# Two float32r parts and paired 64-row halves of TensorE for the attention scores

### What does this kernel compute?

```python
def layernorm(x): return (x - mean(x)) / sqrt(var(x) + 1e-5)
# x: (2, 1024, 256) float32
x = x + 0.5 * moe(layernorm(x), Wg, w1, w2)      # 8 experts, top 2, d_ff 1024
x = x + attention(layernorm(x), Wq, Wk, Wv, Wo)
x = x + 0.5 * moe(layernorm(x), Wg, w1, w2)

def attention(x, Wq, Wk, Wv, Wo):                # 16 heads, 4 key heads, head size 16
    q, k = rope(x @ Wq), rope(x @ Wk)
    v = x @ Wv
    scores = q @ k.T / sqrt(16) + slope[head] * minimum(key - query, 0)
    scores = where(key > query, -inf, scores)
    return (softmax(scores) @ v) @ Wo
```

### What does the change do?

Queries and keys are split into two float32r parts instead of three bf16 parts. A score is now 48 rows of products, two rows for the distance term and, in the second pass only, two rows for the shift: 50 or 52 rows. Even heads lie on partitions 0 to 63 and odd heads on partitions 64 to 127, and the keys stand in both halves. TensorE's order takes, for each unit, a score of an even head, a maximum score of an odd head, a maximum score of an even head and a score of an odd head. Pieces of 256 columns or less take both heads of one parity in one bank, so that one reduce or exponential serves two heads (20 units per parity and group). A mask is two bf16 matmuls of 64 rows, each for 64 columns of a head. Four banks hold maxima in a ring, which the transposes share; three hold scores; one, in place of two, holds the sums. Values and probabilities stay float32, with four buffers of probabilities instead of two. Each group has its own loads and semaphore, and the loads of groups 0 to 2 are issued within project. The loops over groups are unrolled. Project makes one rounding copy and one subtraction for each tensor, where it made two copies and two subtractions.

```diff
-PARTS = 3
-MEETS = [PARTS - s for s in range(PARTS)]
-PROWS = sum(MEETS) * HD
-SHIFT_ROWS, ALIBI_ROWS = 2, 6
-KROWS = PROWS + SHIFT_ROWS + ALIBI_ROWS
-def project(nc, X, x_dram, Wq, Wk, Wv, consts, held, q_dram, k_dram, qt, kt, v_all):
+PARTS = 2
+PROWS = 3 * HD
+ALIBI_ROWS, SHIFT_ROWS = 2, 2
+MROWS = PROWS + ALIBI_ROWS
+KROWS = MROWS + SHIFT_ROWS
+PAIRS = HEADS // 2
+PARITY = 2
+LANES = (0, 64)
...
-        scratch = (q_dram, k_dram)
-        def leave_second(eng, c, i):
-            m = rows[i]
-            eng.wait_ge(s_p1, 2 * c + i + 1)
-            eng.tensor_tensor(parts[i][c % 2][0:m, 2, :, :], rot[i][c % 2][0:m, :, :],
-                              parts[i][c % 2][0:m, 1, :, :], ALU.subtract).then_inc(s_p2[i], 1)
+        fixed = terms[0][0:FIXED, 0:2, :]
+        fixed_hi = terms[0][0:FIXED, 2:4, :].bitcast(F32R)
+        fixed_lo = terms[1][0:PARITY * 2 * PAIRS, :, :].bitcast(F32R)
...
+            sp.wait_ge(s_rounded, 2)
+            for par, lane in enumerate(LANES):
+                rows = slice(par * 2 * PAIRS, (par + 1) * 2 * PAIRS)
+                for row, src in ((PROWS, fixed_hi), (PROWS + 1, fixed_lo)):
+                    sp.dma_start(qt[lane + row:lane + row + 1, :, :].bitcast(F32),
+                                 src[rows].bitcast(F32)).then_inc(s_placed, 16)
+                sp.dma_start(kt[lane + PROWS:lane + KROWS, :, :].bitcast(F32),
+                             fixed_hi[FIXED // 2:FIXED].bitcast(F32)).then_inc(s_placed, 16)
...
+                elif (c + 1) * CHUNK > SEQ:
+                    load_group(sp, q_dram, k_dram, qt, kt, c - 1, loaded)
...
-                if c:
-                    leave_second(pool, c - 1, 0)
-            leave_second(pool, CHUNKS - 1, 0)
...
+def load_group(sp, q_dram, k_dram, qt, kt, n, loaded):
+    b, kv = divmod(n, KV_HEADS)
+    for par, lane in enumerate(LANES):
+        q = slice(par * PAIRS + 2 * kv, par * PAIRS + 2 * kv + 2)
+        sp.dma_start(kt[lane:lane + 2 * HD, n, :].bitcast(F32),
+                     k_dram[b, :, :, :, kv, :].rearrange("e j m t -> (e j m) t")).then_inc(loaded[n], 16)
+        sp.dma_start(kt[lane + 2 * HD:lane + 3 * HD, n, :].bitcast(F32),
+                     k_dram[b, :, :, 0, kv, :].rearrange("e j t -> (e j) t")).then_inc(loaded[n], 16)
+        sp.dma_start(qt[lane:lane + 2 * HD, 2 * n:2 * n + 2, :].bitcast(F32),
+                     q_dram[b, 0, :, :, q, :].rearrange("e j (o h) t -> (e j) o (h t)", o=1).to_broadcast(
+                         [HD, 2, 2 * SEQ])).then_inc(loaded[n], 16)
+        sp.dma_start(qt[lane + 2 * HD:lane + 3 * HD, 2 * n:2 * n + 2, :].bitcast(F32),
+                     q_dram[b, 1, :, :, q, :].rearrange("e j h t -> (e j) h t")).then_inc(loaded[n], 16)
+GROUP_LOADS = 8
+ROUNDS = [(c, j, max(j * P, c * BANK), BANK * (c + 1) - max(j * P, c * BANK))
+          for c in range(2) for j in range((c + 1) * BANK // P)]
+NR = len(ROUNDS)
+EXP_UNITS = [(None,) if 2 * w <= BANK else (0, 1) for _, _, _, w in ROUNDS]
+MAX_PIECES = [(3, 0, BANK), (2, 0, 3 * P), (1, 0, 2 * P), (0, 0, P),
+              (4, 0, BANK), (5, 0, BANK), (6, 0, BANK), (7, 0, BANK),
+              (7, BANK, BANK), (6, BANK, 3 * P), (5, BANK, 2 * P), (4, BANK, P)]
+EACH = [len(u) for u in EXP_UNITS]
+UPTO = [sum(EACH[:r]) for r in range(NR + 1)]
+UNITS = UPTO[NR]
+AHEAD = NR - 5
+MAX_ORDER = list(range(AHEAD, NR)) + list(range(AHEAD))
+TURN_LOW, TURN_HIGH, TURN_SHIFTS = 6, 2, 8
...
+def maxima_of(n, r):
+    return n + (2 if r >= AHEAD else 1)
...
+    RING, SCORES, NPROBS = 4, 3, 4
...
+            load_group(sp, q_dram, k_dram, qt, kt, KV_HEADS - 1, loaded)
+            for n in range(GROUPS):
+                shifts(n)
+                if n + KV_HEADS < GROUPS:
+                    load_group(sp, q_dram, k_dram, qt, kt, n + KV_HEADS, loaded)
...
+            def hide_future(bank, at, w, kind, p, lane, done):
+                for half in range(2):
+                    cols = at + half * P // 2
+                    out = (bank[:, cols:cols + P // 2] if p is not None else
+                           bank[:, 0:2 * w].rearrange("p (h x) -> p h x", h=2)[:, :, cols:cols + P // 2])
+                    ident = masks[lane:lane + P // 2, 4 * P:4 * P + (P // 2 if p is not None else P)]
+                    table = (2 * kind + half) * P
+                    mm = pe.matmul(out, masks[lane:lane + P // 2, table:table + P],
+                                   ident if p is not None else ident.rearrange("p (h x) -> p h x", h=2),
+                                   start=False, stop=True, skip_group_check=True)
+                mm.then_inc(done, 1)
...
+            def max_unit(m, r, x, par):
+                i, k0, w = MAX_PIECES[r]
+                p, lane, use = EXP_UNITS[r][x], LANES[par], USE["max", m, r, x, par]
+                bank = ring[use % RING]
+                if use >= RING:
+                    pe.wait_ge(emptied, use - RING + 1)
+                for at, q in enumerate((p,) if p is not None else (0, 1)):
+                    mm = pe.matmul(bank[:, at * w:(at + 1) * w], qt[lane:lane + MROWS, 2 * m + q, i * P:(i + 1) * P],
+                                   kt[lane:lane + MROWS, m, k0:k0 + w], start=(at == 0), stop=True, skip_group_check=True)
+                if k0 + w == (i + 1) * P:
+                    hide_future(bank, w - P, w, 0, p, lane, filled[par])
+                else:
+                    mm.then_inc(filled[par], 1)
+            def exp_unit(n, r, x, par):
+                c, j, q0, w = ROUNDS[r]
+                p, lane, k = EXP_UNITS[r][x], LANES[par], PARITY * (exp_count(n, r, x) - 1) + par
+                bank = score[k % SCORES]
+                if k >= SCORES:
+                    pe.wait_ge(expd, k - SCORES + 1)
+                keys = kt[lane:lane + KROWS, n, j * P:(j + 1) * P]
+                if p is None:
+                    mm = pe.matmul(bank[:, 0:2 * w].rearrange("p (h x) -> p h x", h=2), keys,
+                                   qt[lane:lane + KROWS, 2 * n:2 * n + 2, q0:q0 + w],
+                                   start=True, stop=True, skip_group_check=True)
+                else:
+                    mm = pe.matmul(bank[:, 0:w], keys, qt[lane:lane + KROWS, 2 * n + p, q0:q0 + w],
+                                   start=True, stop=True, skip_group_check=True)
                 if q0 == j * P:
-                    mm = pe.matmul(score[s % NS][:, 0:P], future[:, :], identb[:, :], start=False,
-                                   stop=True, skip_group_check=True)
-                mm.then_inc(scored, 1)
-            def v_round(n, t):
-                j, q0, w = EXP_PIECES[t]
-                c = q0 // BANK
-                if t == 0:
-                    pe.wait_ge(v_low, n + 1)
-                if t == 2 * (QT_TILES // 2):
-                    pe.wait_ge(v_high, n + 1)
-                if j == 0:
-                    wait(pe, osb_ok, 2 * n + c - 1)
-                pe.wait_ge(expd, STEPS * n + GROUP * (t + 1))
+                    hide_future(bank, 0, w, 1, p, lane, scored[par])
+                else:
+                    mm.then_inc(scored[par], 1)
...
+                for r in range(NR):
+                    m = maxima_of(n, r)
+                    if r == AHEAD and m < GROUPS:
+                        pe.wait_ge(loaded[m], 16 * GROUP_LOADS)
+                    for x in range(EACH[r]):
+                        exp_unit(n, r, x, 0)
+                        if m < GROUPS:
+                            max_unit(m, r, x, 1)
+                            max_unit(m, r, x, 0)
+                        exp_unit(n, r, x, 1)
+                    if r == TURN_HIGH and n:
+                        turn_out(n - 1, 1)
+                    if r == TURN_LOW:
+                        turn_out(n, 0)
+                    if r == TURN_SHIFTS and n + 1 < GROUPS:
+                        turn_shifts(n + 1)
+                    if r == 0 and n:
+                        v_round(n - 1, NR - 2)
+                        v_round(n - 1, NR - 1)
+                    elif r == 4:
+                        v_round(n, 2)
+                        v_round(n, 3)
+                    elif r not in (0, 3, NR - 1):
+                        v_round(n, r - 1)
...
+            def exponentials(n, r, x, par):
+                w, p = ROUNDS[r][3], EXP_UNITS[r][x]
+                k = PARITY * (exp_count(n, r, x) - 1) + par
+                act.wait_ge(scored[par], exp_count(n, r, x))
+                to = probs[r % NPROBS][:, :, 0:w].rearrange("p (h a) q -> p h a q", a=PARITY)
+                if p is None:
+                    act.activation(to[:, :, par, :], score[k % SCORES][:, 0:2 * w].rearrange("p (h q) -> p h q", h=2),
+                                   ACT.Exp).then_inc(expd, 1)
+                else:
+                    act.activation(to[:, p, par, :], score[k % SCORES][:, 0:w], ACT.Exp).then_inc(expd, 1)
...
+            def reduce_unit(m, r, x, par):
+                i, k0, w = MAX_PIECES[r]
```

(162 more changed lines are left out.)

371 lines of the change are left out of this document (118 added, 253 removed).

### Where does the old version spend its time?

The page is one execution under the profiler, slowest core; times in us unless marked ns, Lnnn a source line. Parts: engine busy times, 40 slices in busy tenths (PEclk is TensorE's granted clock), DMA queues, the critical chain, the costliest instruction groups (busy, mean ns, idle before and its releaser), DMA issues. The chain is left out here.

```text
span 1028.7 us, 19429 instructions
## 1 busy us (share of the span) xinstructions
PE 882.4 (86%) x6412; PEld 692.5 (67%) x6412; DVE 579.7 (56%) x1378; ACT 493.4 (48%) x1111; POOL 237.6 (23%) x198
## 2 busy tenths in 40 slices
PE   6289999999956837979999999888729999999994
PEld 6289999999954612433444344327718999999994
DVE  6744445554406868757777777505675444455540
ACT  6144444555413420746756666663715444445540
POOL 0124433344331530000000000000021444333423
PEclk9999999999987956989999999998558999999997
DMA  9215544444227188930000000000731455454414
GB/s 319 99 42 134 129 122 121 115 92 101 49 38 200 52 182 109 117 95 2 0 1 1 0 1 1 1 1 1 239 110 52 111 133 127 122 120 115 91 21 108
DMA packets 60887, 89.35 MB, mean 87 GB/s; under 512 B 8593, under 2 KB 53393, under 8 KB 60241
## 3 DMA queue, kind: packets, MB, share of 16 engines
q1 hardware_dynamic: 45488, 67.87, 24.1%
q0 software_dynamic: 15360, 20.98, 12.3%
HBM read 67.34 MB, written 26.21 MB: 91 GB/s over the span
## 5 line engine op out<-in xcount | busy, mean ns | idle before, releaser
L1355 ACT ACTIVATE a_probs<-a_score 128x512 f32<-128x512 f32 (+3 forms) x384 | 173.9, 490 | 135.6 <-PE a_score L1261 103.6
L1370 DVE TENSOR_REDUCE a_piecemax<-a_mscore 128x1 f32<-128x512 f32 (+3 forms) x384 | 193.4, 551 | 64.3 <-PE a_mscore L1246 32.9
L1242 PE MATMUL a_mscore<-kt,qt 104*128 (+3 forms) x384 | 128.7, 353 | 22.9 <-SPq L1187 16.9
L1258 PE MATMUL a_score<-qt,kt 104*128 (+3 forms) x384 | 127.5, 338 | 17.8 <-ACT a_probs L1355 7.3
L1258 PEld LDWEIGHTS a_score<-qt,kt 104*128 (+1 forms) x384 | 37.1, 97 | 109.3 <-ACT a_probs L1355 54.5
L668 DVE SCALAR_TENSOR_TENSOR hlo_a<-up_a,hhi_a 128x320 fp32r<-128x320 f32 x128 | 62.9, 491 | 75.8 <-ACT hhi_a L510 72.8
L668 DVE SCALAR_TENSOR_TENSOR hlo_b<-up_b,hhi_b 128x320 fp32r<-128x320 f32 x128 | 62.9, 491 | 75.7 <-ACT hhi_b L510 72.7
L322 POOL DMA_INDIRECT accumulated<-ysb_b,row_out_b x40 | 62.8, 1569 | 129.6 <-ACT ysb_b L518 105.0
L322 POOL DMA_INDIRECT accumulated<-ysb_a,row_out_a x40 | 62.6, 1566 | 129.8 <-ACT ysb_a L518 105.4
L433 PE MATMUL down_a<-w2hi_a,hhi_a 128*128 128x256 f32 x320 | 92.2, 288 | 0.0
L433 PE MATMUL down_b<-w2hi_b,hhi_b 128*128 128x256 f32 x320 | 92.2, 288 | 0.0
(11 more groups left out here) (266 smaller groups left out, 1975.7 us busy)
## 6 DMA issues: line engine op xcount, KB each, us to landing
w1raw_a<-in_L_ffn_w SPq DMA_DIRECT2D x8, 1024.0 KB, 6.2
w2raw_a<-in_L_ffn_w SPq DMA_DIRECT2D x8, 1024.0 KB, 5.3
w1raw_b<-in_L_ffn_w SPq DMA_DIRECT2D x8, 1024.0 KB, 6.2
w2raw_b<-in_L_ffn_w SPq DMA_DIRECT2D x8, 1024.0 KB, 5.3
q_parts<-p_parts SPq DMA_DIRECT2D x4, 768.0 KB, 4.1
qt<-q_parts SPq DMA_DIRECT2D x6, 512.0 KB, 21.4
qt<-q_parts SPq DMA_DIRECT2D x6, 384.0 KB, 15.3
X<-in_L_attn_x SPq DMA_DIRECT2D x4, 512.0 KB, 6.5
```

What stands on the lines that cost most here:

```text
L1242: mm = pe.matmul(mscore[m % NM][:, 0:w], qt[:, n * GROUP + hh, i * P:(i + 1) * P], kt[:, n, k0:k0 + w], start=True, stop=True)
L1258: mm = pe.matmul(score[s % NS][:, 0:w], kt[:, n, j * P:(j + 1) * P], qt[:, n * GROUP + hh, q0:q0 + w], start=True, stop=True)
L1355: act.activation(probs[t % 2][hh][:, 0:w], score[s % NS][:, 0:w], ACT.Exp).then_inc(expd, 1)
L1370: dve.tensor_reduce(piecemax[:, hh, t:t + 1], mscore[m % NM][:, 0:MAX_PIECES[t][2]], AX.X, ALU.max, negate=True).then_inc(reduced, 1)
```

### How long did it take before?

| what | before |
|---|---|
| measured time, median of 3 | 1028.14 us |
| the profiled execution's own time | 1030.52 us |
| its span in the trace | 1028.7 us |
| TensorE matmuls busy | 882.4 us (86%) |
| VectorE busy | 579.7 us (56%) |
| ScalarE busy | 493.4 us (48%) |
| GpSimd busy | 237.6 us (23%) |
| mean granted TensorE clock | 0.928 |

### Did it help?

New time over old: 0.9509, so faster.

The changed kernel takes 978.09 us (median of four runs, 974.71 to 980.5), against 1028.37 us for the kernel before in the same comparison: a ratio of 0.9509, with a 95% interval of 0.9477 to 0.954. That is 50.3 us less. The profiled execution has a span of 976.5 us and a mean granted clock of 0.916, against 1028.7 us and 0.928.

What follows compares the result with a forecast made beforehand. TensorE was taken to bound attend before the change and VectorE after it, at about 25 us a group. From 1028 us, 75 for attend and 10 net for loads and fixed rows were subtracted: 943 us, between 908 and 992.

Steps and rivals of the forecast that it cites:

- a kernel whose halves hardly overlap, near 990 us: Attend: if the halves overlap only partly or not at all, more banks and fewer units still save 30 to 45 us.
- That TensorE was the full engine: Attend before the change: TensorE busy 28.7 of 30 us, VectorE 22.1, ScalarE 19.2; a group takes 36 us.
- That float32r costs no rate: TensorE matmuls: float32r streams nearly a column a cycle at 2.4 GHz, one matmul of 256 or 320 columns every 129 ns.
- That VectorE becomes the limit, at 22 us of work and 25 us a group,: Attend after the change: VectorE's 28 wide units, shifts and outputs take 22 us a group, about 25 with gaps.
- That TensorE needs 21 us a group: Attend with halves side by side: scores about 8 us, value products 7.7, masks 4 to 5; some 21 a group.
- That loads and fixed rows give 10 us net: The 16.9 us load wait mostly goes; float32 scratch and fixed-row copies give some back; 10 us net saved.
- The sum: Whole kernel: 1028 us less 75 and less 10 gives 943 us.
- The rival that the clock falls: Attend: TensorE, no longer full, gets half its clock, doubling its 21 us; ends near 1040 us; chance of slower 0.07.
- the 75: Attend: eight groups take 200 us instead of 290, less start and end where pairing helps less; 75 us saved.

### Why was the prediction right in direction and range and wrong in its parts?

The forecast was 943 us, between 908 and 992, and faster; the kernel took 978.09 us. The direction and the range held, but the kernel gained 50.3 us where 85 were forecast. That the range held is in part luck: it was wide enough for a kernel whose halves hardly overlap, near 990 us, and that is not what happened. The main cause of the gain is that the score matmuls of an even and an odd head run side by side on the two 64-row halves of TensorE, with enough banks to keep them going: a group of four heads went from 35.8 to 27.5 us, 58 us over the seven periods between the eight groups. The rest of the 65.2 us that attend gave is mostly one wait for loads. With the scores of even and odd heads all put on one half, and no other edit, a group took 65.8 us and the kernel 1227.74 us; there TensorE was granted half its clock as well, and by my estimate such a group would take 33 to 35 us at the full clock, so that the pairing itself is worth 5 to 7 of the 8.3 us. With the halves in use but three banks for maxima and two for scores, as before, instead of four and three, a group took 32.0 us, which keeps 3.8 of the 8.3. That kernel took 1032.85 us, as slow as the kernel before, because the projections of queries, keys and values took longer, as in the changed kernel, and the clock fell in the last group. The Trainium skill, TensorE: Matmul & The Clock Gate, section Part 3: Packing small matmuls, says that matmuls in different tiles of the array run concurrently; by that rule the trace agrees, with two 512-column matmuls on opposite halves starting 0.02 us apart and the next pair following 0.39 us later, masks included, where the columns of two such matmuls take 0.43 us one after the other.

**That TensorE was the full engine** was right: it was busy 28.7 of 30 us, and the gain of a group lies in its own work. Scores, masks and the waits between them took 25.0 us of a group before and 17.0 us after, while the value products (probabilities times values) and the transposes took 10.7 and 10.5.

**That float32r costs no rate** held for the streamed columns: a masked pair of 512 columns takes 0.39 us and one of 384 takes 0.33, and 128 columns at 2.4 GHz are 0.05. It did not hold for loading the weights: one load for a score took 0.10 us before, in bf16, and takes 0.19 in float32r.

**That VectorE becomes the limit, at 22 us of work and 25 us a group,** was wrong. It is busy 24.5 of the 27.5 us, which looks like it, but with half of its columns left out, a group still took 27.5 us. It limits only the opening of the attention stage (attend), where maxima run alone: there the same cut saved 7.8 us.

**That TensorE needs 21 us a group** was the step that failed. The changed kernel's timeline, cut at the value products, adds up to 27.5 us: 9.1 us of value products (I had 7.7, because I read a batch of 1.07 us as 640 columns, where the trace has 512; such a batch holds the engine 0.99 us, and a group took 9.5 us already before), 1.4 us of transposes, which I had left out, 10.3 us of masked rounds (scores of one block of 128 keys for the four heads, with a piece on the diagonal), and 6.7 us of the four rounds without masks. The last two are 17.0 us where I had 12 to 13 for scores and masks. The columns of the rounds without masks would stream in 3.4 us if every pair overlapped; they take as long as they would one after the other. In those rounds TensorE waits for ScalarE to empty a score bank: the fourth score waits for the first exponential, the value products come only behind it, and ScalarE idles under them. A fourth score bank, with the reduces halved so that a smaller ring cost nothing, brought a group to 26.1 us. So 1.4 us of the miss is that chain, and some 3 us are the value products and transposes that I had sized too small. The rest, some 3 us of scores and masks, I put down to TensorE's in-order sequence, which is not shown: it was not taken apart further. The Trainium skill, TensorEngine Tiling (Array Packing), section PSUM Bottleneck, says that tiling speeds up TensorE and not the emptying of PSUM; the trace agrees for ScalarE, behind whose exponentials TensorE waits up to 0.8 us for a score bank, and not for VectorE, whose halved work left a group at 27.5 us.

**That loads and fixed rows give 10 us net** was wrong in sign. The wait of 16.9 us for the loads of three groups did go; its mark on the end was smaller, since the one period that held it was 42.9 us instead of 35.8. But project, the stage that makes queries, keys and values, took 14.3 us longer: the rows of the distance term were staged in the buffers of the rotary products, and VectorE waited 11.2 us until their copies had landed. With these rows staged where the first products do not need the buffer, attend started 9.4 us earlier and the kernel took 970.31 us; as attend started up to 3.3 us apart in kernels with the same project, 6 to 9 us of that belong to the wait. In the prediction these copies were a small cost, and the buffer that they keep was not thought of.

**The sum.** Attend gave 65.2 us instead of the 75, and the load wait of 17 besides, that I had put there; project took 14.3. The two misses, about 27 us in attend and its wait, and about 7 in project beyond the 7 I had set against the loads, are the 35 us between forecast and result.

**The rival that the clock falls** because TensorE is no longer full did not come true for the change: the granted clock is 1.00 from 450 to 630 us. It was no idle worry. The clock fell in the last group of the kernel with fewer banks (down to 0.50, with the stretch 18.5 us longer). It also fell in the kernel with all scores on one half (0.50 to 0.61 in every 30 us from 420 to 840), though there TensorE read as full.

### What carries over to other kernels?

When matmuls are made to run side by side, count again what empties the banks: here the fourth score bank was worth 1.4 us a group once the reduces were light, and with two banks fewer more than half of a group's gain was gone. A busy engine is not a limit until cutting its work moves the time; VectorE at 88% was not one. Where constants are staged through a buffer that the next stage needs, the time until they have landed is on the path, however few bytes they are.

### What was not expected of the hardware?

TensorE's granted clock was not tied to its busy time. With one half of the rows in use, TensorE was busy 30.00 of 30 us and was granted 0.50; the changed kernel, with both halves in use, is busy 29.68 and is granted 1.00. The changed kernel shows the same within itself, from one stretch with maxima only to one where second scores and value products run as well:

```profile
405.00:410.00 5.00, 5.00 (x26) 3.65 (x25) 5.00 (x11) 0.00 (x0) 0.00 (x0) 0.50 0.00 0
...
445.00:450.00 5.00, 5.00 (x57) 2.26 (x55) 4.75 (x10) 3.37 (x8) 0.00 (x0) 1.00 0.00 0
```

In the first the engine reads as full and stays at 1.2 GHz; in the second it is at 2.4 GHz. Nor is it a matter of the halves alone: the opening uses both and stays at 0.50, and the last group of the kernel on one half, which has value products and no maxima between its scores, was granted 1.00 while busy 9.98 of 10 us. The Trainium skill, TensorE: Matmul & The Clock Gate, section What's actually happening, says that the gate is set by how busy the array has been recently. By the busy time of the trace this does not hold here, and the measurement decides; what counts as busy for the gate can't be read from these runs. It did not cost the changed kernel much, since the opening is limited by VectorE, but the kernel on one half spent 65.8 us on a group that way.
